# Mixer A: five states of each chunk multiplied by B token by token on ScalarE, y summed by fp32 transposes

## The diff under test

ScalarE now multiplies du by B for states 5, 7, 9, 11 and 13 of each chunk. For this, TensorE turns du and the B rows of the chunk so that tokens lie on the partitions, ScalarE keeps them and multiplies by B as a scale per partition (four activations of 128x256 a state), and TensorE turns the products back into the two PSUM banks that the rows of B use too. The scan of those states reads the product from PSUM and the decay from SBUF. GpSimd feeds no state any more. TensorE sums y with tokens on the partitions: for each step it takes four blocks of the product with C as weights and passes the identity, in transpose mode, added up in PSUM. So z is made with tokens on the partitions, the gate works so, and its result is turned back by TensorE and copied by ScalarE before the projection. The work for the next chunk stands at other states. The diff is cut to its core.

```diff
-    BY_POOL = [NST + 10, 2 * NST + 5, 2 * NST + 10] + [3 * NST + n for n in (3, 6, 9, 12)]
-    BY_VECTOR = [m for m in range(NST * NCH) if m not in BY_POOL]
+    BY_TOKEN = [g * NST + n for g in range(NCH) for n in (5, 7, 9, 11, 13)]
+    BY_VECTOR = [m for m in range(NST * NCH) if m not in BY_TOKEN]
+    TURNS = {1: 0, 2: 1, 3: 2}
+    B_USES = []
+    for m in range(NST * NCH):
+        if m % NST in TURNS:
+            B_USES.append(("turned", m // NST * len(TURNS) + TURNS[m % NST]))
+        B_USES += [("product", m * FT), ("product", m * FT + 1)] if m in BY_TOKEN else [("row", m)]
 
     def fed(m):
-        return len([i for i in BY_VECTOR if i <= m]), len([i for i in BY_POOL if i <= m])
+        return len([i for i in BY_VECTOR if i <= m])
...
-    b_sb = sb("b_sb", [P, 2, CH])
+    by_token = sb("by_token", [P, 2, CH // P, DI])
+    b_token = sb("b_token", [P, CH // P, NST])
...
+    OUTPUT = [TURN0, TURN1, PROJECT]
+    USES = [[TAPS0, TAPS1, XPROJ, DT0, DT1, Z0, Z1], [TAPS0, TAPS1, *OUTPUT, XPROJ, DT0, DT1, Z0, Z1],
+            [TAPS0, TAPS1, *OUTPUT, XPROJ, DT0, DT1, Z0, Z1], [CENTRE0, VAR0, *OUTPUT, CENTRE1, VAR1, CENTRE2, VAR2],
+            OUTPUT]
...
+    def b_bank(what):
+        return B + B_USES.index(what) % 2
+
+    def decay_at(m):
+        return decayed_in[:, m % FEED, :] if m // FT in BY_TOKEN else ps[:, A + m % NA, :]
+
+    def du_turned(g, half):
+        return du[:, half, cols((g + 2) % NCH)]
...
+            def z_of(c, half, bank):
                 b, t0 = divmod(c * CH, SEQ)
-                return nc.tensor.matmul(ps[:, bank, :], w_in[:, DI + f * P:DI + (f + 1) * P],
-                                        xp[:, b, PADC + t0:PADC + t0 + CH], start=True, stop=True)
+                for i in range(BLOCKS // 2):
+                    t = PADC + t0 + (half * BLOCKS // 2 + i) * P
+                    last = nc.tensor.matmul(ps[:, bank, i * DI:(i + 1) * DI], xp[:, b, t:t + P], w_in[:, DI:2 * DI],
+                                            start=True, stop=True)
+                return last
+
+            def turn_back(g, f, bank):
+                pe.wait_ge(yz_ready, g * FT + f + 1)
+                for i in range(BLOCKS):
+                    last = nc.tensor.transpose(ps[:, bank, i * P:(i + 1) * P], y_tok[:, f, i * P:(i + 1) * P], k.eye[:, :])
...
-                    if n in (0, 3):
-                        in_turn(g, TAPS0 + n // 3)
-                    if n in (1, 4):
-                        convolution(g + 1, n // 4, O, TAPS // 2, TAPS).then_inc(o_ready, 1)
-                if g and n == 6:
-                    in_turn(g, PROJECT)
-                if g + 1 == NCH and n in (0, 8, 12):
-                    in_turn(g, {0: CENTRE0, 8: CENTRE1, 12: CENTRE2}[n])
-                if g + 1 == NCH and n in (3, 10, 14):
-                    in_turn(g, {3: VAR0, 10: VAR1, 14: VAR2}[n])
+                    if n in (0, 2):
+                        in_turn(g, TAPS0 + n // 2)
+                    if n in (1, 3):
+                        convolution(g + 1, n // 2, O, TAPS // 2, TAPS).then_inc(o_ready, 1)
+                if g + 1 == NCH and n in (0, 9, 12):
+                    in_turn(g, {0: CENTRE0, 9: CENTRE1, 12: CENTRE2}[n])
+                if g + 1 == NCH and n in (2, 11, 14):
+                    in_turn(g, {2: VAR0, 11: VAR1, 14: VAR2}[n])
+                if g and n in (4, 5, 7):
+                    in_turn(g, {4: TURN0, 5: TURN1, 7: PROJECT}[n])
                 if g + 1 < NCH:
-                    if n == 8:
+                    if n == 9:
                         in_turn(g, XPROJ)
-                    if n in (10, 12):
-                        in_turn(g, DT0 + (n - 10) // 2)
+                    if n in (11, 13):
+                        in_turn(g, DT0 + (n - 11) // 2)
...
+            def free_for(what):
+                i = B_USES.index(what)
+                if i >= 2:
+                    kind, n = B_USES[i - 2]
+                    if kind == "row":
+                        pe.wait_ge(bu_ready, fed(n))
+                    if kind == "turned":
+                        pe.wait_ge(turn_kept, n + 1)
+                    if kind == "product":
+                        pe.wait_ge(scanned, n + 1)
+
+            def turn_tokens(g, what):
+                n = g * len(TURNS) + what
+                bank = b_bank(("turned", n))
+                free_for(("turned", n))
+                if what < 2:
+                    pe.wait_ge(du_ready, g + 1)
+                    for i in range(BLOCKS):
+                        t, f = g * CH + (what * 2 + i // 2) * P, i % 2
+                        last = nc.tensor.transpose(ps[:, bank, i * P:(i + 1) * P], du[:, f, t:t + P], k.eye[:, :])
+                else:
+                    pe.wait_ge(rows_kept, g + 1)
+                    for i in range(BLOCKS):
+                        t = g * CH + i * P
+                        last = nc.tensor.transpose(ps[:, bank, i * NST:(i + 1) * NST], x_rows[0:NST, t:t + P],
+                                                   k.eye[0:NST, 0:NST])
+                last.then_inc(turn_ready, 1)
 
             def broadcast(m):
                 g, n = divmod(m, NST)
                 if n == 0 and g:
                     pe.wait_ge(o_read, use(g - 1, XPROJ) + 1)
-                if m in BY_POOL:
+                if n in TURNS:
+                    turn_tokens(g, TURNS[n])
+                if m in BY_TOKEN:
+                    pe.wait_ge(token_ready, BY_TOKEN.index(m) + 1)
+                    for f in range(FT):
+                        free_for(("product", m * FT + f))
+                        for i in range(BLOCKS):
+                            last = nc.tensor.transpose(ps[:, b_bank(("product", m * FT + f)), i * P:(i + 1) * P],
+                                                       by_token[:, BY_TOKEN.index(m) % 2, i, f * P:(f + 1) * P], k.eye[:, :])
+                        last.then_inc(product_ready, 1)
                     return
-                i = BY_VECTOR.index(m)
-                if i >= 2:
-                    pe.wait_ge(bu_ready, i - 1)
-                nc.tensor.matmul(ps[:, B + i % 2, :], sel[:, n, :], rows[:, cols(g)], start=True, stop=True)\
+                free_for(("row", m))
+                nc.tensor.matmul(ps[:, b_bank(("row", m)), :], sel[:, n, :], rows[:, cols(g)], start=True, stop=True)\
                     .then_inc(b_ready, 1)
...
-                        nc.tensor.matmul(ps[:, Y + f, :], skip[:, f, :], u[:, f, cols(g)], start=True, stop=False)
+                        for i in range(BLOCKS):
+                            t = g * CH + i * P
+                            nc.tensor.matmul(ps[:, Y + f, i * P:(i + 1) * P], u[:, f, t:t + P], skip[:, f, :],
+                                             start=(i == 0), stop=False, skip_group_check=True)
                     pe.wait_ge(hc_ready, s + 1)
-                    nc.tensor.matmul(ps[:, Y + f, :], k.eye[:, :], hc[:, s % WAITING, :],
-                                     start=False, stop=(n == NST - 1)).then_inc(y_added, 1)
+                    for i in range(BLOCKS):
+                        last = nc.tensor.matmul(ps[:, Y + f, i * P:(i + 1) * P], hc[:, s % WAITING, i * P:(i + 1) * P],
+                                                k.eye[:, :], start=False, stop=(n == NST - 1 and i == BLOCKS - 1),
+                                                is_transpose=True, skip_group_check=True)
+                    last.then_inc(y_added, 1)
...
+            in_turn(NCH, TURN0)
+            in_turn(NCH, TURN1)
             in_turn(NCH, PROJECT)
...
+            def keep_turned(g, what):
+                n = g * len(TURNS) + what
+                act.wait_ge(turn_ready, n + 1)
+                if g == 0 and what == 0:
+                    act.wait_ge(norm.normed, NCH)
+                bank = b_bank(("turned", n))
+                if what < 2:
+                    nc.scalar.activation(du_turned(g, what), ps[:, bank, :], ACT.Copy).then_inc(turn_kept, 1)
+                else:
+                    nc.scalar.activation(b_token[:, :, :].rearrange("p i n -> p (i n)"), ps[:, bank, 0:BLOCKS * NST],
+                                         ACT.Copy).then_inc(turn_kept, 1)
+
+            def token_product(m, i):
+                g, n = divmod(m, NST)
+                j = BY_TOKEN.index(m)
+                if i == 0:
+                    act.wait_ge(turn_kept, (g + 1) * len(TURNS))
+                    if j >= 2:
+                        act.wait_ge(product_ready, (j - 1) * FT)
+                last = nc.scalar.activation(by_token[:, j % 2, i, :], du_turned(g, i // 2)[:, i % 2 * DI:(i % 2 + 1) * DI],
+                                            ACT.Copy, scale=b_token[:, i, n:n + 1])
+                if i == BLOCKS - 1:
+                    last.then_inc(token_ready, 1)
+
+            def turned_back(g, f):
+                turn(g, TURN0 + f)
+                nc.scalar.activation(yz[:, f, :], ps[:, O, :], ACT.Copy).then_inc(o_read, 1)
...
```

(118 more changed lines are left out.)

## The computation

```python
x_dbl = u @ x_proj_w.T
dt, Bm, Cm = jnp.split(x_dbl, [DT_RANK, DT_RANK + D_STATE], axis=-1)
delta = jax.nn.softplus(dt @ dt_proj_w.T + dt_proj_b)
A = -jnp.exp(A_log)
def step(h, inp):
    d_t, b_t, c_t, u_t = inp
    dA = jnp.exp(d_t[..., None] * A)
    dBu = d_t[..., None] * b_t[:, None, :] * u_t[..., None]
    h = dA * h + dBu
    y_t = jnp.einsum('bdn,bn->bd', h, c_t)
    return (h, y_t)
...
y = y + u * D
y = y * jax.nn.silu(z)
out = y @ out_proj_w.T
```

## The kernel as it stood

| what | value |
|---|---|
| time, median of 3 runs | 1026.11 us (1024.89 to 1029.7) |
| the profiled execution's own time | 1023.39 us |
| its span | 1021.6 us |
| busy: TensorE, VectorE, ScalarE, GpSimd | 94%, 72%, 56%, 59% |
| Mixer A's scans | first starts at 36.3 us, last at 259.8 us |
| 200 to 240 us: TensorE, VectorE, ScalarE, GpSimd busy | 36.29, 40.00, 22.33, 39.06 us |
| one table load of ScalarE; one activation of 128x1024; one copy of 128x512 from PSUM | 1.28; 1.05; 0.58 us |
| one decay of ScalarE (128x512) | 0.69 us |
| one fp32 product of 512 columns on TensorE (two instructions) | 1.02 us |

### Its profile

One profiled execution on the slowest core, in us unless ns is written; L12 is line 12 of the kernel. 1 busy time (PEld: TensorE's weight loads), 2 busy tenths in 40 slices (PEclk: granted clock), 3 DMA queues, 4 the chain that ended last, 5 costly groups with the idle time before them and its releaser, 6 DMA issues. The chain is left out here.

```text
span 1021.6 us, 16186 instructions
## 1 busy us (share of the span) xinstructions
PE 958.9 (94%) x4727; PEld 679.7 (67%) x4727; DVE 735.4 (72%) x1202; ACT 569.0 (56%) x1048; POOL 601.0 (59%) x469
## 2 busy tenths in 40 slices
PE   6888999989899999999999889989999999999997
PEld 2323333333566899999997446666657899999996
DVE  3899999999488566666666676865687566666666
ACT  6664665655443455555554776775733555555553
POOL 2589897999521856887423278530303856966432
PEclk9999999998999999999999999999999999999999
DMA  4223223352522034321004000000602122421004
GB/s 153 65 73 85 73 83 74 86 116 90 160 60 69 17 91 140 48 90 45 33 22 122 24 0 1 1 1 1 200 21 70 24 83 88 112 67 56 31 25 129
DMA packets 69248, 69.71 MB, mean 68 GB/s; under 512 B 14952, under 2 KB 51568, under 8 KB 69168
## 3 DMA queue, kind: packets, MB, share of 16 engines
q1 hardware_dynamic: 64176, 58.44, 19.6%
q0 software_dynamic: 4992, 10.23, 3.9%
HBM read 58.00 MB, written 10.62 MB: 67 GB/s over the span
## 5 line engine op out<-in xcount | busy, mean ns | idle before, releaser
L796 POOL TENSOR_TENSOR a_hc<-a_h,a_c_sb 128x512 f32<-128x512 f32 x128 | 159.4, 1269 | 25.9 <-DVE a_h L696 25.9
L481 PE MATMUL ps<-a_hc,eye 128*128 128x512 f32 x256 | 134.7, 642 | 9.7 <-POOL a_hc L796 9.0
L613 ACT ACTIVATE ps<-a_delta,a_neg_a 128x512 f32<-128x512 f32 x128 | 87.1, 689 | 74.4 <-DVE a_h L696 72.8
L481 PEld LDWEIGHTS ps<-a_hc,eye 128*128 128x128 f32 x256 | 45.6, 196 | 77.4 <-POOL a_hc L796 39.9
L696 DVE TENSOR_TENSOR_SCAN a_h<-ps,a_state,a_b_u 128x512 f32<-128x512 f32 x64 | 78.7, 1269 | 1.0 <-ACT ps L613 0.8
L1196 PE MATMUL ps<-g_ring_rounded,g_q_hi_rounded 128*128 x312 | 77.1, 337 | 0.0
L1196 PE MATMUL ps<-f_ring_rounded,f_q_hi_rounded 128*128 x312 | 77.0, 337 | 0.0
L1049 POOL DMA_INDIRECT f_rows<-xn_rows,f_source x39 | 37.2, 954 | 67.0 <-DVE f_source L1672 39.7
L1049 POOL DMA_INDIRECT g_rows<-xn_rows,g_source x39 | 37.1, 953 | 66.9 <-DVE g_source L1672 41.2
L696 DVE TENSOR_TENSOR_SCAN a_h<-ps,a_b_u 128x512 f32<-128x512 f32 x64 | 75.1, 1208 | 1.9 <-ACT ps L613 1.7
L676 DVE TENSOR_TENSOR a_b_u<-a_du,ps 128x1024 f32<-128x1024 f32 x57 | 68.2, 1196 | 0.1
(11 more groups left out here) (476 smaller groups left out, 2753.6 us busy)
## 6 DMA issues: line engine op xcount, KB each, us to landing
a_c_sb<-c_rows SPq DMA_DIRECT2D x64, 256.0 KB, 3.4
f_ring<-in_gu SPq DMA_DIRECT2D x16, 469.0 KB, 4.5
g_ring<-in_gu SPq DMA_DIRECT2D x16, 469.0 KB, 4.4
f_ring<-in_dn SPq DMA_DIRECT2D x8, 512.0 KB, 6.4
g_ring<-in_dn SPq DMA_DIRECT2D x8, 512.0 KB, 6.1
xn_rows<-f_work SPq DMA_DIRECT2D x8, 256.0 KB, 4.0
f_rows<-token_rows SPq DMA_DIRECT2D x8, 256.0 KB, 4.7
xn_rows<-g_work SPq DMA_DIRECT2D x8, 256.0 KB, 4.0
```

The source lines that it names most:

```text
L481: nc.tensor.matmul(ps[:, Y + f, :], k.eye[:, :], hc[:, s % WAITING, :], start=False, stop=(n == NST - 1)).then_inc(y_added, 1)
L613: nc.scalar.activation(ps[:, A + m % NA, :], delta[:, f, cols(g)], ACT.Exp, scale=neg_a[:, f, n:n + 1])\
L796: nc.gpsimd.tensor_tensor(hc[:, m % WAITING, :], h[:, s % DEPTH, :], c_sb[:, i % RING, :], ALU.mult)\
```

## Measured

Change in run time: +5.8%.

The changed kernel took 1087.61 us (median of 10 runs, 1081.08 to 1091.8) against 1026.48 us before in the same session: a ratio of 1.058, 95% interval 1.054 to 1.061. It is slower by 61 us. The profiled execution took 1083.95 us, its span is 1082.1 us.

A forecast was written before the change was run, and what follows sets the result against it. The prediction took VectorE, hardly ever idle in Mixer A, to set the end. Its sum was 1026 - 15.5 (products) + 29 (waits) + 0.7 (stage end) = 1040 us, stated as 1036 for partial overlap, range 1014 to 1050.

The forecast's parts named there:

- The change takes 15.5 us (13 products of 1.20 us) off VectorE: In Mixer A, VectorE's products with B fall from 57 to 44, taking 15.5 us off the path.
- TensorE doesn't set the end: In Mixer A, TensorE's sums get cheaper, four transposes about 0.5 us against 1.0, and it stays behind VectorE.
- TensorE is late: At states 7, 9, 11 and 13, a bank freed two scans later delays TensorE, then ScalarE's decay, wanted 2.5 us on.
- Waits come back, 39 us against 10 before: VectorE's waits in Mixer A come to some 39 us against 10 before, so 29 us more.
- sums with x in the next chunk: VectorE's add, behind a transpose and the 1.99 us projection, waits 2.5 us a chunk.
- the subtraction that makes the low rows behind x_proj: VectorE's wait at x_proj (2.0 us, two copies) was put at 1.2 us a chunk.
- the two dt: Waits at dt 0 and dt 1 of each chunk, put at 1.2 and 2.4 us.
- ScalarE's Silu block: VectorE, with one product fewer to cover the two loads and two activations, waits 1.7 us a chunk.
- the last chunk's norm: Waits in the norm of the last chunk come to about 2 us.
- the gate: The wait at the gate was put at 1.6 us a chunk.
- The end of the stage gains 0.7 us: At the end of Mixer A, a transpose and a copy add 0.7 us.
- As the waits may overlap in part, 1036 instead of 1040: For Mixer A's returning waits, possible partial overlap lowered the summed 1040 us to a stated 1036 us.

## Review

### Why the prediction was wrong

The direction and most of the places were right, the size was not: the prediction said 1036 us with a range from 1014 to 1050, and 1087.6 us was measured, 61 us over the kernel before. The main cause of the outcome is the order of TensorE's work. A row of B goes into a PSUM bank that still holds half of an earlier state's product, and TensorE stands ahead of it until VectorE has scanned with that (65.0 us in 21 waits), and then it does y's sums and the eight transposes of the next product before it comes to the projection of the chunk before and to x_proj and dt of the next, for which VectorE is by then waiting. With just these one state earlier, ahead of those sums and transposes, the kernel took 1048.8 us, 39 us less.

Point by point:

- *The change takes 15.5 us (13 products of 1.20 us) off VectorE.* The products went, but VectorE's busy time in the stage fell by 10.5 us only (220.9 to 210.4). Added up one by one, its instructions fell by 14.6 us (232.1 to 217.5). But back to back they overlap, by about 0.09 us each (two scans of 1.27 take 2.45 us), and a wait ends that: the overlap in all fell from 11.2 to 7.1 us.
- *TensorE doesn't set the end, since four transposes take about 0.5 us where an identity product takes 1.0.* At full clock four do take 0.5 to 0.6 us (eight in 1.04). Its busy time did fall, from 211.5 to 205.5 us in a longer stage, but TensorE's lateness set much of the end, which its busy time doesn't show.
- *TensorE is late since the second product of states 7, 9, 11 and 13 needs a bank that VectorE frees only by a multiplication two scans later.* The wait is there, but it is small: 2.8 us in all. The long one is a step ahead of it, where the row of B of the states between needs the bank from which a scan reads the product before.
- *Waits come back, 39 us against 10 before.* This is the step that failed: they were 72 us. Every wait that was forecast appeared, and nearly all were larger. Measured against forecast, in us over the stage: sums with x in the next chunk 13.1 for 7.5; the subtraction that makes the low rows behind x_proj 5.9 for 3.6; the two dt 4.9 for 3.6 and 9.2 for 7.2; ScalarE's Silu block (two table loads and up to two activations in a row) 10.1 for 6.8; the last chunk's norm 4.8 for 2; softplus 2.0 for 3; the gate 8.4 for 1.6 a chunk. Rows of B that came late cost 5.6 us, forecast at nothing.
- *What was left out of their sizes.* The sum took TensorE at full clock. After a stand of 5.3 us the granted clock was 0.50, that is 1.2 GHz, and eight transposes took 1.97 us instead of 1.04. This agrees with the Trainium skill, "TensorE: Matmul & The Clock Gate", in its section "Why this matters for your kernels", which warns that an idle gap between bursts of matmuls puts the engine back to the lower clock. A wait made the work behind it slow, and this made the next wait longer. With TensorE kept busy by products that add zero, in the same order of work, the kernel took 1071.3 us, 16 us less, and the waits for TensorE's work were then nearly those forecast: sums with x 7.4 us for 7.5, low rows 3.7 for 3.6, the two dt 3.7 for 3.6 and 7.8 for 7.2. So for these the clock is what was missing. With the earlier places as well the kernel took 1046.0 us, only 2.8 us under the places alone. Not the clock, but a size set too small, are the waits at the Silu block (9.9 us there for 6.8), at the gate (9.1) and for rows of B (4.9 for nothing). The forecast also has no term for the time of ScalarE's token products, 0.495 us each and 39.6 us in all; what part of the waits behind ScalarE comes from them was not tested.
- *The end of the stage gains 0.7 us.* It got longer by 4.3 us in the last wait alone (6.4 us against 2.1). Of this, 1.8 us are the last projection, which took 3.78 us at half clock, before 1.96. At full clock, in the kernel with the earlier places, the same wait was 3.8 us, so the added transposes and copies cost about 1.7 us themselves:

```profile
313.71 1.11 PE L411 MATMUL ps<-eye,a_y_tok 128*128 128x128 f32 x4 [0.69 <-ACT a_yz L637]
315.51 3.78 PE L434 MATMUL ps<-a_yz,a_w_out 128*128 128x512 f32 x4 [0.69 <-ACT a_yz L637]
319.32 0.69 DVE L770 TENSOR_TENSOR x<-x,ps 128x512 f32<-128x512 f32 x1 [6.43 <-PE ps L434]
```

- *No term for what comes behind the stage.* That part of the span was 7.8 us longer. In its first 7.7 us the clock was 0.53, before 1.00, which fits the slow end of the stage; the whole of it isn't accounted for, and in the five other kernels it was 1.5 to 6 us.
- *As the waits may overlap in part, 1036 instead of 1040.* The correction went the wrong way. Nothing was saved by overlap: the waits add up to 72 us on VectorE, one behind the other. That each took away a lead which would have hidden another is my reading and was not tested by itself.

What each half costs: with y summed by transposes and all products on VectorE the kernel took 1041.7 us, 15 us over before. In the profiled executions its stage is 17 us longer: 10 us are VectorE's busy time (GpSimd no longer makes seven products) and 7 us waits. So the products token by token, meant to take work off VectorE, added 46 us. What stays open is how the last 19 to 22 us over the kernel before, left after the earlier places, would go: with those, VectorE still waits for 38.4 us, about 10 of it behind ScalarE's Silu block, and moving the block two steps ahead won 2.5 us, less than the spread of the runs.

### What to carry to other kernels

When work moves off the engine that sets the end, look at what the engines behind it now wait for, in their own order: a wait on a shared bank holds up everything after it in the stream, and here moving that work one place ahead was worth 39 us without changing any of it. An engine's idle share doesn't tell whether its work comes in time. When forecasting such waits on TensorE, also price what follows them at half clock if it will stand for some microseconds.

### What the runs showed of the hardware

TensorE's weight loads follow the clock too: eight took 0.91 us at 118.6 us and 1.57 us at 127.9 us. The clock can also fall without long stands: with y summed by transposes and all products with B left to VectorE, no weight load of TensorE waited longer than 2.8 us, and the granted clock in the stage was 0.81, against 0.96 before, where identity products of 512 columns did the same sums. The Trainium skill says in "TensorE: Matmul & The Clock Gate", section "PE-mode transpose", that a transpose doesn't count as busy in the way a matmul does. The run fits that but doesn't show it, as TensorE also had less to do; and over 4.5 us of nearly nothing but transposes, from 118 us in the changed kernel, the clock stayed full. A scan with its decay in SBUF and its other input in PSUM took what one the other way round takes (1.265 and 1.270 us).
